# Shift turned by VectorE, a lead of 14, transposed down product returned through device memory

## The edit

- LEAD becomes 14. The shift is split and sent in four groups of four heads instead of two of eight. Each group is transposed in blocks of 32x32 by VectorE, stored with four transfers and loaded with two; TensorE's transpose and ScalarE's copy of it are gone.
- The down product is formed with features on partitions (4 products of 128x128 with 512 columns), turned in 32x32 blocks by VectorE, written to device memory by four transfers in runs of 32 numbers, and read back with one; ScalarE's copy is gone. Statistics start at slot 90, the final sum at 95.
- The ternary weights are made in pieces at slots 2 to 19. For the first sequence the rows of q are loaded before those of k are ready. The zeros of the value tensors are written at slot -78.
- The sum steps of slot pairs 2, 10 and 26 are divided over two slots, and those of pairs 0 and 6 follow the transposed scores instead of preceding them.
- The separate tiles `x1` and `o_sb` are gone: `z` and `t_sb` are overwritten.

```diff
-LEAD = 24
+LEAD = 14
...
-SETUP = -56
+HALVED = (2, 10, 26)
+LATE = (0, 6)
...
-        shift_dram = nc.dram_tensor("shift_dram", [2, 2, H // 2, S], BF16).ap()
+        shift_dram = nc.dram_tensor("shift_dram", [4, 2, 4, S], BF16).ap()
+
+        t_dram = nc.dram_tensor("t_dram", [S // T, T, D], F32).ap()
...
-        shift = [sb(f"shift{g}", [P, 2, H // 2, T], BF16) for g in range(2)]
-        shiftT = [sb(f"shiftT{g}", [2 * (H // 2) * T, P], BF16) for g in range(2)]
+        shift = [sb(f"shift{g}", [P, 2, 4, T], BF16) for g in range(4)]
+        shift_b = [sb(f"shift_b{g}", [P, 32], BF16) for g in range(4)]
...
-            def rows_in(b):
-                wait(sp, sm["parts_stored"], 12 * DMA * (b + 1))
-                wait(sp, sm["scoresT_ready"], UNITS * (b - 1))
-                for which, rows in ((0, q_rows), (1, k_rows)):
-                    for hp in range(2):
-                        sp.dma_start(rows[b % 2][TILE * hp:TILE * hp + ROWS, :, :],
-                                     part_dram[which].rearrange("(r hp) k q -> hp k r q", hp=2)[hp]
-                                     ).then_inc(sm["rows_loaded"], DMA)
+            def rows_in(b, which):
+                wait(sp, sm["parts_stored"], 12 * DMA * (b + 1) if b else 6 * DMA * (which + 1))
+                if which == 0:
+                    wait(sp, sm["scoresT_ready"], UNITS * (b - 1))
+                rows = (q_rows, k_rows)[which]
+                for hp in range(2):
+                    sp.dma_start(rows[b % 2][TILE * hp:TILE * hp + ROWS, :, :],
+                                 part_dram[which].rearrange("(r hp) k q -> hp k r q", hp=2)[hp]
+                                 ).then_inc(sm["rows_loaded"], DMA)
...
             def shift_out(b, g):
-                wait(sp, sm["shift_copied"], 2 * b + g + 1)
-                wait(sp, sm["shift_loaded"], 4 * DMA * b + 2 * DMA * (g - 1))
-                sp.dma_start(shift_dram[g].rearrange("c h (t q) -> (c h t) q", t=T),
-                             shiftT[g][:, :]).then_inc(sm["shift_stored"], DMA)
-                wait(sp, sm["shift_stored"], 2 * DMA * b + DMA * (g + 1))
+
+                wait(sp, sm["shift_turned"], 4 * b + g + 1)
+                wait(sp, sm["shift_loaded"], 8 * DMA * b + 2 * DMA * (g - 3))
+                for a in range(4):
+                    sp.dma_start(shift_dram[g].rearrange("c h (t a i) -> (c h t) a i", t=T, a=4)[:, a, :],
+                                 shift_b[g][32 * a:32 * a + 32, :]).then_inc(sm["shift_stored"], DMA)
+                wait(sp, sm["shift_stored"], 16 * DMA * b + 4 * DMA * (g + 1))
                 for hp in range(2):
...
 
+            def t_spread(b):
+
+                wait(sp, sm["t_turned"], b + 1)
+                wait(sp, sm["t_moved"], DMA * b)
+                for a in range(4):
+                    sp.dma_start(t_dram.rearrange("(c j) t (a i) -> a j t c i", c=4, a=4)[a],
+                                 t_b[32 * a:32 * a + 32, :, :, :]).then_inc(sm["t_spread"], DMA)
+
+            def t_move(b):
+                wait(sp, sm["t_spread"], 4 * DMA * (b + 1))
+                wait(sp, sm["stored"], DMA * b)
...
-                    rows_in(due(n, -32))
-                if due(n, -6) is not None:
-                    shift_out(due(n, -6), 0)
-                if due(n, 10) is not None:
-                    shift_out(due(n, 10), 1)
+                if due(n, -54) == 0:
+                    rows_in(0, 0)
+                if due(n, -44) == 0:
+                    rows_in(0, 1)
+                for g, at in enumerate((-7, 1, 9, 17)):
+                    if due(n, at) is not None:
+                        shift_out(due(n, at), g)
+                if due(n, -30) is not None and due(n, -30) > 0:
...
                 if due(n, 28) is not None:
                     x_back(due(n, 28))
-                if due(n, 95) is not None:
-                    o_out(due(n, 95))
+                if due(n, 82) is not None:
+                    t_spread(due(n, 82))
+                if due(n, 84) is not None:
+                    t_move(due(n, 84))
...
+            def setup_sums():
+                take_misc(sm["thr_done"], 1)
                 pe.wait_ge(sm["abs_done"], 1)
-                nc.tensor.matmul(sums[:, 0:2], ones[:, :], ff_abs[:, 0, :], start=True, stop=True
+                nc.tensor.matmul(misc[:, 0:2], ones[:, :], ff_abs[:, 0, :], start=True, stop=True
                                  ).then_inc(sm["abs_summed"], 1)
...
-                    for t in range(FT):
-                        last = nc.tensor.transpose(ring[0][:, n, t * P:(t + 1) * P],
-                                                   ff_nat[:, n, t * P:(t + 1) * P], ident[:, :])
+
+            def setup_turn(n):
+                take_misc(sm["ffT_copied"], n + 1)
+                pe.wait_ge(sm["ternary_done"], n + 1)
+                for t in range(FT):
+                    last = nc.tensor.transpose(misc[:, t * P:(t + 1) * P], ff_nat[:, n, t * P:(t + 1) * P], ident[:, :])
...
-                    wait(pe, sm["shift_loaded"], 4 * DMA * b + 2 * DMA * (s // 16 + 1))
+                if s % 8 == 0:
+                    wait(pe, sm["shift_loaded"], 8 * DMA * b + 2 * DMA * (s // 8 + 1))
                 wait_ring(pe, "score", b, s)
                 for hp in range(2):
...
+            def sum_step(b, w, half):
+
                 quad, kt = w // T, w % T
                 i, g = quad % 2, quad // 2
                 n = (2 * w) % RING
                 first, final = i == 0 and kt == 0, i == 1 and kt == T - 1
-                if w == 0:
-                    wait(pe, sm["v_copied"], b + 1)
-                if first:
...
+                if half == 0:
...
+                    if first:
+                        wait(pe, sm["sumsT_done"], 2 * b + g)
+                    wait(pe, sm["exp_done"], UNITS * b + 2 * w + 2)
                     for j in range(4):
-                        last = nc.tensor.matmul(sums[32 * j:32 * j + 32, 0:kt * P], v_one[b % 2][:, kt, i, 4 * g + j, :],
-                                                probs[n + j // 2][:, j % 2, 0:kt * P], start=False, stop=final)
-                last.then_inc(sm["summed"], 1)
+                        nc.tensor.matmul(sums[32 * j:32 * j + 32, kt * P:], v_one[b % 2][:, kt, i, 8, :],
+                                         probs[n + j // 2][:, j % 2, kt * P:], start=first, stop=False)
+                else:
+                    wait(pe, sm["masked"], UNITS * b + 2 * w + 2)
+                    for j in range(4):
+                        last = nc.tensor.matmul(sums[32 * j:32 * j + 32, kt * P:(kt + 1) * P],
+                                                v_only[b % 2][:, kt, i, 4 * g + j, :], diag[n + j // 2][:, j % 2, :],
+                                                start=False, stop=False)
+                    if kt:
...
+                            last = nc.tensor.matmul(sums[32 * j:32 * j + 32, 0:kt * P],
+                                                    v_one[b % 2][:, kt, i, 4 * g + j, :],
+                                                    probs[n + j // 2][:, j % 2, 0:kt * P], start=False, stop=final)
+                    last.then_inc(sm["summed"], 1)
+
+            def whole_step(b, w):
+                sum_step(b, w, 0)
+                sum_step(b, w, 1)
 
             def transpose4(src, ready):
                 for t in range(T):
...
-            def down(b, t):
-                if t == 0:
-                    take_misc(sm["t_copied"], b + 1)
-                    wait(pe, sm["gelu_done"], 2 * b + 2)
+            def down(b, f):
+                if f == 0:
+                    take_misc(sm["t_turned"], b + 1)
                     if b == 0:
                         pe.wait_ge(sm["down_centred"], 1)
-                for f in range(FT):
-                    last = nc.tensor.matmul(misc_t[:, t, :], hT[:, f, t * P:(t + 1) * P], downT[:, f, :],
-                                            start=f == 0, stop=f == FT - 1)
-                if t == T - 1:
+                wait(pe, sm["gelu_done"], 2 * b + 1 + f // 2)
+                last = nc.tensor.matmul(misc[:, :], downT[:, f, :], hT[:, f, :], start=f == 0, stop=f == FT - 1)
+                if f == FT - 1:
                     last.then_inc(sm["t_ready"], 1)
...
-                    sum_step(step_at(n)[0], step_at(n)[1])
+                if step_at(n):
+                    b, w, half = step_at(n)
+                    pair = (n - half) % UNITS
+                    if pair in HALVED:
+                        sum_step(b, w, half)
+                    elif half == 1 and pair not in LATE:
+                        whole_step(b, w)
...
-                for t, at in enumerate((76, 78, 80, 82)):
-                    if due(n, at) is not None:
-                        down(due(n, at), t)
+                for f, at in enumerate((76, 78, 80, 82)):
+                    if due(n, at) is not None:
+                        down(due(n, at), f)
...
                     score_unit(*score_at(n))
```

(130 more changed lines are left out.)

81 lines of the change are left out of this document (27 added, 54 removed).

## The program it belongs to

```python
def _L0_attn_ref(x, Wq, bq, Wk, bk, Wv, bv, gamma, beta):    # 16 heads of 8
    q, k, v = x @ Wq.T + bq, x @ Wk.T + bk, x @ Wv.T + bv    # split into heads
    p = softmax(q @ k.T / sqrt(512))                         # NaN cleaned
    p = p * triu(ones((s, s)))       # after the softmax: the sum is over all keys
    return _layernorm(x + p @ v) * gamma + beta

def _ternary_linear(x, w):           # weights -1, 0, 1; x over its RMS
    alpha = mean(abs(w))
    w_t = sign(w) * (abs(w) > 0.5 * alpha)
    return (x / (rms(x) + 1e-8)) @ w_t.T

def _L0_ffn_ref(x, w_up, w_down):    # 128 -> 512 -> 128
    return _ternary_linear(gelu(_ternary_linear(x, w_up)), w_down)

x = x + _layernorm(_L0_attn_ref(_layernorm(x), ...))
x = x + _layernorm(_L0_ffn_ref(_layernorm(x), ...))
```

## Where the time went without the edit

| | |
|---|---|
| profiled execution | 1035.03 us, span 1033.3 us |
| TensorE busy | 856.9 us (83%) |
| VectorE busy | 806.4 us (78%) |
| ScalarE busy | 757.6 us (73%) |
| GpSimd busy | 649.7 us (63%) |
| mean granted clock of TensorE | 0.981 |
| ScalarE copy `t_sb<-misc` | 16 times, 586 ns |
| ScalarE copy `shiftT<-misc` | 32 times, 255 ns |
| VectorE transpose `sums_t<-sums` of 128x512 | 32 times, 717 ns |
| `q_rows<-part_dram`, `k_rows<-part_dram`, issue to landing | 5.9 us, 10.0 us |
| `xn_res<-xn_dram` (256 KB), issue to landing | 2.9 us |
| `out_dram<-o_sb` (256 KB), issue to landing | 2.3 us |

### One profiled run, no edit

One profiled execution on the slowest core, in us unless ns is written; L12 is line 12 of the kernel. 1 busy time (PEld: TensorE's weight loads), 2 busy tenths in 40 slices (PEclk: granted clock), 3 DMA queues, 4 the chain that ended last, 5 costly groups with the idle time before them and its releaser, 6 DMA issues.

```text
span 1033.3 us, 24458 instructions
## 1 busy us (share of the span) xinstructions
PE 856.9 (83%) x9197; PEld 367.1 (36%) x9197; DVE 806.4 (78%) x1489; ACT 757.6 (73%) x1043; POOL 649.7 (63%) x1217
## 2 busy tenths in 40 slices
PE   3347888899998989998999989899989998888844
PEld 1102333343433334343434333343434343333322
DVE  2478988979797979889797979798897969794321
ACT  2204777888888888888888888888888887878742
POOL 5412547577766667676777666676767767455752
PEclk9998999999999999999999999999999999999976
DMA  3345343425134251525152342516251423300000
GB/s 99 83 96 87 84 84 84 84 56 108 47 96 82 64 114 54 109 69 94 54 108 49 98 81 63 114 54 115 63 93 53 94 55 79 49 13 23 23 4 17
DMA packets 100646, 74.92 MB, mean 73 GB/s; under 512 B 8488, under 2 KB 100392, under 8 KB 100520
## 3 DMA queue, kind: packets, MB, share of 16 engines
q1 hardware_dynamic: 100528, 73.36, 32.5%
HBM read 39.19 MB, written 34.08 MB: 71 GB/s over the span
## 4 chain that ended last, share of the span: by engine, by line
PE 59%; ACT 18%; issue 11%; DVE 5%; POOL 4%; DMA 2%; SPq 1%; POOLq 0%; ACTq 0%; DVEq 0%
PE sums L380 12%; ACT probs L591 11%; PE ring L341 10%; PE ring L355 8%; PE misc L439 6%; PE ring L365 6%; PE sums L389 5%; PE sums L384 4%; ACT xr L513 2%; DVE neg_max L682 2%; ACT a_out L513 2%; PE misc L417 2%; PE misc L412 2%; PE misc L423 1%; PE misc L451 1%
## 5 line engine op out<-in xcount | busy, mean ns | idle before, releaser
L682 DVE TENSOR_REDUCE neg_max<-ring 128x2 f32<-128x1024 f32 x512 | 619.0, 1216 | 117.1 <-PE ring L355 110.7
L591 ACT ACTIVATE probs<-ring 128x1024 f32<-128x1024 f32 x512 | 512.2, 1022 | 150.0 <-PE ring L341 146.0
L877 POOL TENSOR_SCALAR_AFFINE_SELECT diag<-probs 128x256 f32<-128x256 f32 x512 | 209.5, 410 | 285.9 <-ACT probs L591 263.9
L355 PE MATMUL ring<-k_rows,q_rows 48*128 48x512 bf16 x1024 | 202.1, 393 | 86.3 <-ACT probs L591 70.1
L341 PE MATMUL ring<-q_rows,k_rows 50*128 50x512 bf16 x1024 | 199.1, 387 | 7.8 <-DVE neg_max L682 6.5
L380 PE MATMUL sums<-probs,v_one 128*32 128x512 f32 (+3 forms) x2048 | 192.4, 448 | 0.6 <-DVE sums_t L734 0.3
L389 PE MATMUL sums<-probs,v_one 128*32 128x128 f32 (+2 forms) x1536 | 118.3, 380 | 0.0
L355 PEld LDWEIGHTS ring<-k_rows,q_rows 48*128 48x128 bf16 x1024 | 50.1, 95 | 155.3 <-ACT probs L591 115.5
L384 PE MATMUL sums<-diag,v_only 128*32 128x128 f32 x2048 | 103.4, 274 | 1.3 <-POOL diag L877 1.3
L341 PEld LDWEIGHTS ring<-q_rows,k_rows 50*128 50x128 bf16 x1024 | 49.1, 93 | 154.6 <-issue 104.0
L384 PEld LDWEIGHTS sums<-diag,v_only 128*32 128x32 f32 x2048 | 65.3, 110 | 77.1 <-issue 45.3
(11 more groups left out here) (116 smaller groups left out, 1016.4 us busy)
## 6 DMA issues: line engine op xcount, KB each, us to landing
part_dram<-parts SPq DMA_DIRECT2D x192, 128.0 KB, 2.4
q_rows<-part_dram SPq DMA_DIRECT2D x32, 384.0 KB, 5.9
k_rows<-part_dram SPq DMA_DIRECT2D x32, 384.0 KB, 10.0
x_in<-in_L_attn_embedded_dram SPq DMA_DIRECT2D x16, 256.0 KB, 3.1
xn_dram<-xn SPq DMA_DIRECT2D x16, 256.0 KB, 2.4
xn_res<-xn_dram SPq DMA_DIRECT2D x16, 256.0 KB, 2.9
x_res<-in_L_attn_embedded_dram SPq DMA_DIRECT2D x16, 256.0 KB, 2.9
out_dram<-o_sb SPq DMA_DIRECT2D x16, 256.0 KB, 2.3
```

The costliest lines, as they stand in the source:

```text
L355: last = nc.tensor.matmul(ring_of("max", b, u)[:, hp, :], q_rows[b % 2][r:r + ROWS, pair, qt * P:(qt + 1) * P], k_rows[b % 2][r:r + ROWS, ...
L591: nc.scalar.activation(probs[s % RING][:, :, :], ring_of("score", b, s)[:, :, :], ACT.Exp, scale=INV_SQRT_S).then_inc(sm["exp_done"], 1)
L682: nc.vector.tensor_reduce(neg_max[:, 2 * (u // T):2 * (u // T) + 2, u % T], ring_of("max", b, u)[:, :, :], AX_X, ALU.max, negate=True).the ...
L877: nc.gpsimd.affine_select(out=diag[s % RING][:, :, :], in_=probs[s % RING][:, :, kt * P:(kt + 1) * P], compare_op=ALU.is_ge, fill=0.0, bas ...
```

## On the chip

Change in run time: +2.9%.

The changed kernel took 1064.2 us (median of 4 runs, 1060.96 to 1067.6) against 1035.0 us: ratio 1.0291, 95% interval 1.0268 to 1.0313. It is 29 us slower; 1010 us was forecast. Two of its four runs took 1061.0 us and two about 1067.5 us; the profiled one is the longest, 1067.6 us, 3.4 us above the median.

What follows compares the result with a forecast made beforehand. TensorE was taken as nearly full in the steady part, with the largest gain at the start. The terms summed as 1034.9 - 29 + 4 + 6 - 14 + 8 = about 1010 us, range 995 to 1028.

Steps and rivals of the forecast that it cites:

- the steady part: Between start and end: less ScalarE and TensorE work, with the moved sum steps, gains 1 us a sequence, 14 us in all.
- time for the shift to travel: At the start: allowed for within the 14 slots, about 24 us, from first maxima to first transposed scores.
- The adverse case: Each sequence: t's 2,048 runs land after slot 90, VectorE waits about 3 us, near 1045 us; slower overall had chance 0.05.
- The start: Up to the first transposed scores: weights moved, q's rows loaded ahead and fewer slots bring them 29 us earlier.
- The weights moved out of the way and the rows of q loaded ahead: Before the first maxima: 13 us gained by moving ternary weights, some 4 us by loading q's rows ahead.
- The shorter lead: From first maxima to first transposed scores: 14 slots in about 24 us instead of 24 in 36.4, 12 us gained.
- What was to be given back: Ten more slots with maxima cost 4 us; VectorE's weight work in the first sequence costs 6 us.
- The four wide down products: Down product on TensorE, each sequence: about 4 us instead of 4.6 us.
- The end: After the last scores: t's turn, four issues, landing and 2.9 us load replace product and copy, +8 us.

## Looking back

### Why the prediction was wrong

**The main cause.** The change made the kernel slower because a part of the row maxima's shift reached `q_rows` too late. The shift now travels in four groups of eight units each (a unit is one pair of heads and one block of 128 rows), and it is the third group that came late. In these traces SyncE issued its transfers in the order of its program and issued nothing behind a transfer that still waited. Ahead of the group's store stood the stores of q's parts for a later sequence, and these waited until the loads of the rows of q and k had landed. In the sequence at 548 us the group was ready at 556.3 us, k's load landed at 560.6 us, the six stores were issued, the group's store followed at 565.45 us, and TensorE stood still from 569.2 to 571.1 us. With nothing changed but the order, the shift's transfers ahead of those stores, the kernel took 1034.8 us instead of 1064.2. With the order kept and the parts stored twice, so that the wait in front fell away, it took 1035.8 us. Two different edits that take the same wait away each give back about 29 us, the whole loss.

The Trainium skill, page "DMA: Bandwidth & Descriptors", section "Anatomy of one DMA — SWDGE (gpsimd) path", says that DMA engines do not wait on semaphores, and that a wait is made by the issuing sequencer before it dispatches. The trace agrees: SyncE issued nothing from 550.2 us until k's load had landed at 560.6 us, 9.1 us passed between the end of the group's transpose and the issue of its store, and the store then landed in 1.4 us.

**Why the same wait was harmless before.** It stood at the same place, but k's load was issued 30.6 us before the seventeenth unit of the sequence's transposed scores, which needs what then was the second of two groups of the shift; the change made this 21 us, because the load moved from slot 0 to slot 2 and behind the shift's second group. Only then was the load the last thing that the stores waited for; before, it was GpSimd, which prepares the parts. That the later load made the difference is read from the two traces and was not tried alone.

**The step that failed.** For the steady part the prediction said that VectorE gets a transpose and small operations "and has room" while ScalarE and TensorE lose some work, and it counted 1 us a sequence, 14 us in all, as gained. It asked for each engine how much work it gets, and never followed a group of the shift along its way: ready at slot 9, needed at slot 16, with a store, a load and everything that SyncE has listed ahead of them in between. It allowed "time for the shift to travel" at the start only. The steady part lost instead: 59.6 us a sequence against 56.9 before, and 51.9 us more between the first and the last transposed scores. The 14 us were not there without the late shift either: with the shift's transfers ahead a sequence took 57.65 us, and with one GpSimd sum moved as well 56.95 us, at best what it took before.

**The direct waits are less than the loss.** All of TensorE's waits for the shift add up to 23.6 us, while the kernel with the shift's transfers ahead needs 34.0 us less from the first to the last transposed scores (904.6 instead of 938.6). A part of the rest is the clock: in the 4 us from 572 us on, after a wait of 1.86 us, the granted clock had a mean of 0.60, mostly the 1.2 GHz level, and the kernel with the shift ahead has a mean of 0.973 over its span against 0.956. How the rest divides was not measured.

**The adverse case named the wrong transfers.** The strongest way to the other side was thought to be t's 2,048 short runs, which would share the queues with the stores of k's parts, land after slot 90 and cost 3 us a sequence, 1045 us in all. They landed in 2.2 us, and VectorE never had a wait for `t_sb` of note: 0.5 us in all between 145 and 895 us with the shift in time. Taking the transposed down product and its trip away gave 4 us, mostly of the tail. That a late transfer would stop an engine once a sequence was right; but the transfer was another one, and it was late because it was issued late, not because it was long under way.

**The start was right, for partly wrong readings.** The first transposed scores were forecast at 65 us and came at 62.0 us. They had been read as starting at 94.23 us before; the timeline has them at 89.2 us, so the gain was 27.2 us against 29 forecast. The weights moved out of the way and the rows of q loaded ahead were to bring the first maxima 17 us forward and brought 15.6 (42.2 us instead of 57.8). The shorter lead was to give 12 us and gave 11.6 (19.8 us from the first maxima to the first transposed scores, 31.4 before).

**What was to be given back came out near the forecast.** 6 us were to be given back in the first sequence for the ternary weights, and 4 us for ten more slots with maxima. Two stretches of equal length, each from the first transposed scores on, show the first sequence in the kernel before and in that with the shift ahead (us; PE and PEld busy of the products of the transposed scores alone, with counts; clock, DMA share, GB/s):

```profile
89.00:139.00 50.00, 12.68 (x62) 3.04 (x62) 0.93 0.33 72
```

```profile
61.90:111.90 50.00, 11.07 (x52) 2.71 (x52) 0.86 0.42 81
```

Two products make a unit: 31 units before and 26 after. From the first sequence's first unit to the second's it took 51.5 us before and 60.7 us with the shift ahead, 9.2 us more, with VectorE busy 28.2 of the first 32 us. The granted clock is lower too (0.86 against 0.93); which of the two matters more was not tried. With GpSimd's sum moved as well it took 58.2 us, 6.7 us more than before. From the last sequence's first unit to its last, where the added slots with maxima are, it took 45.6 us before and 48.2 us in the changed kernel and in both of these runs, 2.6 us more. That the weights and the added slots are what these two differences consist of was not tried.

**Less work on TensorE was not there to be had.** The four wide down products were estimated at 4 us instead of 4.6 us. With the shift in time they took 41.7 us for 74 records, eight to a sequence: 4.5 us. TensorE's waits for ScalarE did shrink (from 57.0 to 25.2 us in 750 us), but waits for VectorE's `neg_max` took their place (from 4.1 to 33.0 us).

**VectorE had less room than its busy share said.** Its operations for the shift and for t took 4.3 us a sequence (in ten sequences 17.9, 10.0, 8.5 and 7.0 us), where those for the shift had taken 0.8 us; the prediction had given a number only to the transpose of t, 0.72 us. A part of that is no work: the second step of splitting the shift took 1.13 to 1.24 us instead of 0.17 us once in nearly every sequence, until GpSimd's sum of 1.28 us was done. With the shift in time and that sum moved by one slot, the kernel took 1025.4 us, 9.4 us less than without the move and 0.9% less than the kernel before. The Trainium skill, page "SBUF — State Buffer", section "Who interferes with whom", says that a VectorE instruction with two SBUF inputs contends with a GpSimd instruction that reads SBUF, and that the later one is blocked. The trace agrees: both inputs of the shift's second step lie in SBUF, GpSimd's sum had started 0.18 us before it, and the step ended within 0.04 us of the sum's end.

**The end was right.** 8 us more were forecast for the tail, for t's trip through device memory, and it took 65.0 us instead of 57.4. With the old down product it took 59.7 us, so some 5 us are t's trip; the other 2 us stay without it, with the statistics still at their later slots.

**The account.** Start -27.2 us, late shift +34.0 us, GpSimd's sum beside the splitting of the shift +8.5 us, the rest between the first and last transposed scores +9.4 us (6.7 us in the first sequence and 2.6 us in the last, where 6 and 4 were forecast), end +7.6 us: +32.3 us, the difference of the two profiled spans. Of the forecast's terms only the one of the steady part is off by more than 2 us. Without its 14 us of gain the forecast's sum is 1024 us; the kernel with the shift in time and GpSimd's sum moved took 1025.4 us.

### What to carry to other kernels

- When a change shortens the lead of a value, follow that value through every queue to the engine that needs it. A store behind another store's wait inherits that wait, and no engine's busy share shows it.
- A reused place in device memory is a dependence like any other. Here a second copy of the place, or the urgent transfer issued first, was worth 29 us. Look also at what the wait counts: here stores of q's parts waited for a load of k that reads another place.
- A wait that costs nothing can do so only because its transfer is early. When a transfer moves, check what stands behind the waits for it.
- In this kernel it paid to keep a small VectorE operation on two SBUF inputs out of the slot in which GpSimd starts a long one: 9.4 us.

### What the runs showed of the hardware

- Four products of 128x128 with 512 fp32 columns cost TensorE 4.5 us, sixteen with 128 columns 4.6 us: widening saved 0.1 us. TensorE's weight load took about 0.19 us beside each product of 0.29 us with 128 columns.
- Four stores that write 64 KB each in runs of 128 bytes landed in 2.2 us (median); the 128 KB stores of the parts took 2.4 us.
- A VectorE operation of 128x16 numbers took 0.17 us alone and up to 1.24 us beside GpSimd's sum.
- One idle stretch of TensorE of 1.86 us, which ended at 571.1 us, was followed by 4 us (572 to 576 us) with a mean granted clock of 0.60; from 576 to 580 us it was 1.00.
- The four 2 KB stores of one group of the shift landed in 1.4 us (median), and in 5.1 us in the sequence at 542 us of the run with the parts stored twice, where they were issued right behind six stores of 128 KB.
